# Eight expert tiles of the first round split into two rounds of four, in a convolution and mixture-of-experts block

**Profile.** One profiled execution on the slowest core, in us unless ns is written; L12 is line 12 of the kernel. 1 busy time (PEld: TensorE's weight loads), 2 busy tenths in 40 slices (PEclk: granted clock), 3 DMA queues, 4 the chain that ended last, 5 costly groups with the idle time before them and its releaser, 6 DMA issues.

```text
span 359.6 us, 7572 instructions
## 1 busy us (share of the span) xinstructions
PE 322.7 (90%) x2191; PEld 270.5 (75%) x2191; DVE 240.4 (67%) x812; ACT 172.7 (48%) x359; POOL 219.7 (61%) x255
## 2 busy tenths in 40 slices
PE   1799999999989999999599999999999999998920
PEld 0566666535368888878398899999999999998920
DVE  3488777868667678998447778696455455446744
ACT  2356666554324444333256445456544555546823
POOL 4465544302596976887786474277777777773550
PEclk9999999999999999999979999999999999999985
DMA  7993645584333265919274041223342233229435
GB/s 222 334 240 98 208 165 171 172 298 99 86 95 72 47 130 176 310 52 372 77 242 113 25 115 50 69 83 97 98 111 83 83 87 88 86 67 322 176 104 204
DMA packets 33404, 51.52 MB, mean 143 GB/s; under 512 B 6372, under 2 KB 18296, under 8 KB 32712
## 3 DMA queue, kind: packets, MB, share of 16 engines
q1 hardware_dynamic: 27736, 41.75, 39.1%
q0 software_dynamic: 4320, 8.92, 7.5%
q10 hardware_dynamic: 1312, 0.40, 0.7%
HBM read 28.45 MB, written 19.42 MB: 133 GB/s over the span
## 4 chain that ended last, share of the span: by engine, by line
PE 64%; DVE 17%; DMA 7%; issue 4%; POOL 4%; ACT 2%; SPq 1%; ACTq 1%; POOLq 0%; DVEq 0%
PE psum L1206 16%; PE psum L1190 10%; PE psum L1012 7%; PE psum L1085 5%; PE psum L1183 5%; PE psum L1055 3%; PE psum L1097 3%; PE psum L983 3%; PE psum L959 2%; PE psum L968 2%; PE psum L1175 2%; POOL y_dram L734 2%; DMA xs_dram<-images,idx_dispatch 2%; PE psum L1076 1%; DMA shared<-xs_dram 1%
## 5 line engine op out<-in xcount | busy, mean ns | idle before, releaser
L734 POOL DMA_INDIRECT y_dram<-spec,idx_scatter x71 | 68.8, 970 | 28.8 <-issue 18.3
L704 POOL DMA_INDIRECT xs_dram<-images,idx_dispatch x64 | 62.3, 974 | 32.3 <-issue 17.7
L1206 PE MATMUL psum<-RS,xgt_hl 128*128 x142 | 52.0, 366 | 4.5 <-DVE shared L1671 3.1
L1671 DVE TENSOR_TENSOR shared<-shared,psum 128x384 f32<-128x384 f32 x71 | 38.1, 552 | 21.2 <-ACT shared L895 20.8
L895 ACT ACTIVATE shared<-psum 128x384 f32<-128x384 f32 x71 | 34.3, 488 | 37.0 <-PE psum L1206 36.8
L1206 PE MATMUL psum<-w_hi,xgt_hl 128*128 x142 | 48.8, 344 | 0.0
L1206 PE MATMUL psum<-w_lo,xgt_hl 128*128 x142 | 37.7, 347 | 0.0
L1677 DVE COPY spec<-psum 128x256 f32<-128x256 f32 (+1 forms) x36 | 15.1, 419 | 31.4 <-PE psum L1175 27.1
L631 POOL TENSOR_TENSOR buf<-star 128x512 f32<-128x512 f32 (+1 forms) x8 | 10.2, 1272 | 40.1 <-DVE star L1271 40.1
L1012 PE MATMUL psum<-xp_s,sp 128*64 128x256 f32 x288 | 33.1, 383 | 0.0
L1206 PEld LDWEIGHTS psum<-RS,xgt_hl 128*128 128x128 f32 x142 | 27.4, 193 | 5.6 <-issue 5.6
(11 more groups left out here) (202 smaller groups left out, 702.1 us busy)
## 6 DMA issues: line engine op xcount, KB each, us to landing
shared<-xs_dram SPq DMA_DIRECT2D x71, 65.0 KB, 2.0
w_dram<-shared SPq DMA_DIRECT2D x18, 256.0 KB, 2.1
turned_b<-in_w SPq DMA_DIRECT2D x12, 256.0 KB, 3.7
w_lo<-w_dram SPq DMA_DIRECT2D x2, 1536.0 KB, 8.8
turned_b<-spec SPq DMA_DIRECT2D x8, 256.0 KB, 4.1
rw<-spec SPq DMA_DIRECT2D x8, 256.0 KB, 3.8
images<-y_dram SPq DMA_DIRECT2D x8, 256.0 KB, 4.6
out<-T SPq DMA_DIRECT2D x8, 256.0 KB, 2.0
```

The lines of the kernel that those rows point to most:

```text
L704: pool.indirect_dma_start(xs_dram, bass.IndirectOffsetOnAxis(ap=idx_dispatch[:, b, k, t:t + 1], axis=0), XR[:, 2 * b + t // 4, t % 4, :], ...
L734: pool.indirect_dma_start(y_dram, bass.IndirectOffsetOnAxis(ap=idx_scatter[:, j:j + 1], axis=0), yo[:, b * P:b * P + P], None).then_inc(S[ ...
L1206: mm = pe.matmul(h[:, 0:HID], xgt[j // 2 % 2][xs][:, j % 2 * P:j % 2 * P + P], w_hl[ws][:, cols], start=(n == 0), stop=(n == 2))
L1671: dve.tensor_tensor(hid[j // 2 % 2][j % 2], silu[j % 2], p_h3[j % 2][:, 0:HID], ALU.mult).then_inc(S["f_hid"], 1)
```

**Timings so far.**

- Median of three runs: 364.11 us (362.25 to 364.9)
- Profiled execution: 361.32 us, span 359.6 us
- Mean granted TensorE clock: 0.975
- PE busy: 322.7 us (90% of the span)
- VectorE, ScalarE, GpSimd busy: 67%, 48%, 61%
- Chain that ended last: PE 64%, DVE 17%, DMA 7%, issue 4%, POOL 4%

**Reference program.**

```python
x = x + conv_block(ln_c(x))              # pointwise, star activation, filters in the Fourier domain, pointwise
t = to_tokens(x)                         # 4096 tokens of 128
def ffn(x):                              # on ln_t(t)
    weights, indices = top_k(x @ gate_w.T, 2)
    weights = softmax(weights)
    combine = zeros((N, E)).at[arange(N)[:, None], indices].add(weights)
    for e in range(8):
        h = silu(x @ w1[e].T) * (x @ w3[e].T)      # 384 hidden
        out = out + combine[:, e:e + 1] * (h @ w2[e].T)
    return out
t = t + ffn(ln_t(t))
```

**Modification.** Round 0 (eight tiles, after all eight token tiles of batch 0) becomes two rounds of four tiles, the first of which needs the dispatches of only six token tiles. `transpose_x(0)` is issued ahead of the last projection. An expert word holds four tiles in place of eight. The table of round 1 is finished after `x_low(0)`, that of round 2 in steps 0 and 1, and the later tables keep their steps. The Silu table probe of ScalarE moves behind `x_high(0)`. The sync engine issues the loads of tiles 0 to 3, then that of `w2`, then the rest. The last two loads of `x` share a semaphore.

```diff
+PACK = 4
-FIRST = (0, 8, 16, 24, 40, 72)
+FIRST = (0, 4, 8, 16, 24, 40, 72)
+PARTS = (6, 4)
...
         def round_for(batch, t):
-            return batch if batch == 0 or batch == 1 and t < B_TILES // 2 else batch + 1
+            return 2 * batch + (t >= PARTS[batch]) if batch < 2 else batch + 2
...
             def first_of_round(r):
                 sp.wait_ge(S["q_tables"], r + 1)
-                sp.wait_ge(S[f"d_out{r}"], 16 * (B_TILES if r in (1, 2) else 2 * B_TILES))
+                sp.wait_ge(S[f"d_out{r}"], 32 * ((PARTS[0], B_TILES - PARTS[0], PARTS[1], B_TILES - PARTS[1], B_TILES, B_TILES)[r]))
...
-            for j in range(BUFS):
+            for j in range(FIRST[1]):
                 load(j)
             sp.wait_ge(S["b_cross"], 2 * PAIRS)
             sp.dma_start(w2s, io["w2"]).then_inc(S["w2_in"], 16)
-            for j in range(BUFS, RUN_TILES):
+            for j in range(FIRST[1], RUN_TILES):
...
-            act.activation(table_probe[:, :], mhalf[:, 0:1], ACT.Silu)
...
-            for q in range(2):
-                x_high(q).then_inc(S["f_act"], 1)
+            x_high(0).then_inc(S["f_act"], 1)
+            act.activation(table_probe[:, :], mhalf[:, 0:1], ACT.Silu)
+            x_high(1).then_inc(S["f_act"], 1)
...
             def rank(batch):
-                blocks = B_TILES + 1 + (batch == 1)
+                blocks = B_TILES + 1 + (batch < 2)
...
-                    upto = blocks if t < B_TILES // 2 else B_TILES + 1
+                    upto = blocks if batch < 2 and t < PARTS[batch] else B_TILES + 1
...
-            project(PAIRS - 1, 1)
...
             def hidden(j):
-                if j % BUFS == 0:
-                    word = pe.snap(word_reg, min_val=0, max_val=E ** BUFS - 1)
-                    expert.update({j + k: (word // E ** k) % E for k in range(BUFS)})
+                if j % PACK == 0:
+                    word = pe.snap(word_reg, min_val=0, max_val=E ** PACK - 1)
+                    expert.update({j + k: (word // E ** k) % E for k in range(PACK)})
...
-                if j % BUFS == BUFS - 1 and j + 1 < RUN_TILES:
+                if j % PACK == PACK - 1 and j + 1 < RUN_TILES:
                     pe.wait_ge(S["q_tables"], round_of(j + 1) + 1)
-                    pe.reg_load(word_reg, tile_experts[0:1, j // BUFS + 1:j // BUFS + 2])
+                    pe.reg_load(word_reg, tile_experts[0:1, j // PACK + 1:j // PACK + 2])
...
             transpose_x(0).then_inc(S["f_pe"], 1)
+            project(PAIRS - 1, 1)
...
                 if i == 7:
                     table_numbers(1)
-                    table_rows(1)
...
                 if q == 0:
+                    table_rows(1)
                     residual(PAIRS - 1, 1)
...
+                if p == 0:
+                    table_numbers(2)
                 if p == 1:
+                    table_rows(2)
                     dve.wait_ge(S["b_logit"], PAIRS - 2)
                     choose_best(2)
...
                 if p == 3:
                     place_rest(2)
-                    table_numbers(2)
+                    table_numbers(3)
                 if p == 4:
-                    table_rows(2)
+                    table_rows(3)
```

More of the change, by code:

```diff
@@ L224, in metaformer @@
         idx_scatter = sb("idx_scatter", [P, FIRST[-1]], U32)
-        tile_experts = sb("tile_experts", [1, FIRST[-1] // BUFS], I32)
+        tile_experts = sb("tile_experts", [1, FIRST[-1] // PACK], I32)
         tile_rows = sb("tile_rows", [1, FIRST[-1]], I32)
@@ L333, in metaformer @@
         q_total = [q_total_all[:, r * E:(r + 1) * E] for r in range(ROUNDS)]
-        q_used, q_have, q_wordf = ql2(3 * E), ql2(E), ql2(32 // BUFS)
+        q_used, q_have, q_wordf = ql2(3 * E), ql2(E), ql2(32 // PACK)
         q_power = ql2(32)
@@ L364, in metaformer @@
         S = {n: ctx.enter_context(nc.semaphore(n)) for n in (
-            "ident_in consts_in tab_in x_in0 x_in1 x_in2 x_in3 route_in raw_in0 raw_in1 split_hi split_lo high_out0 high_out1 low_out0 low_out1 w2_in w_hi_in w_lo_in pad_zero coef_zero mhalf_set coef_ps "
+            "ident_in consts_in tab_in x_in0 x_in1 x_in2 route_in raw_in0 raw_in1 split_hi split_lo high_out0 high_out1 low_out0 low_out1 w2_in w_hi_in w_lo_in pad_zero coef_zero mhalf_set coef_ps "
             "coef_hi coef_lo coef_in a_stats a_aggr a_eps a_rstd a_norm a_tr a_xl wp_in wp_hi wp_lo a_xc a_xp a_pw a_conv a_rw1 a_relu_s "
@@ L370, in metaformer @@
             "b_gate b_logit q_slots q_iota q_token q_tri q_dve q_ready q_exp_done q_count q_rank q_mixed q_place "
-            "q_tables d_out0 d_out1 d_out2 d_out3 d_out4 pad_far pad_in f_pe f_act f_dve f_h f_silu f_hid f_ht "
+            "q_tables d_out0 d_out1 d_out2 d_out3 d_out4 d_out5 pad_far pad_in f_pe f_act f_dve f_h f_silu f_hid f_ht "
             "rs_zero k_zero w_zero r_cat c_weighed c_weighed_b c_sum c_done out_sent").split()}
@@ L450, in _ @@
                 sp.dma_start(T[:, 4 * i0:4 * i1, :].rearrange("p (i q) c -> p i (q c)", q=4), x_pairs[:, i0:i1, :])\
-                    .then_inc(S[f"x_in{c}"], 16)
+                    .then_inc(S[f"x_in{min(c, 2)}"], 16)
             def load_piece(n):
@@ L670, in _ @@
             pool.memset(q_used, 0.0).then_inc(S["q_iota"], 1)
-            for b in range(BUFS):
-                pool.memset(q_power[:, b::BUFS], float(E ** b)).then_inc(S["q_iota"], 1)
+            for b in range(PACK):
+                pool.memset(q_power[:, b::PACK], float(E ** b)).then_inc(S["q_iota"], 1)
             fold_rows(PAIRS - 1, 1)
@@ L1380, in phase_a @@
                     if isinstance(i, int) and i == 1:
-                        for c in (2, 3):
-                            dve.wait_ge(S[f"x_in{c}"], 16)
+                        dve.wait_ge(S["x_in2"], 32)
                     stats("a", i + 2, u)
@@ L1521, in place_slots @@
                 ranks = rank_at(batch, n + 2)
-                if batch == 1:
-                    then(dve.tensor_copy(q_total[1], ranks[:, n + 1, :]))
+                if batch < 2:
+                    then(dve.tensor_copy(q_total[2 * batch], ranks[:, n + 1, :]))
                 then(dve.tensor_copy(q_total[round_for(batch, n)], ranks[:, n, :]))
@@ L1589, in table_experts @@
                                               in1=q_power[0:1, 0:n], op0=ALU.min, op1=ALU.mult))
-                then(dve.tensor_reduce(q_wordf[0:1, 0:n // BUFS], q_digit[0:1, 0:n].rearrange("p (n b) -> p n b", b=BUFS),
+                then(dve.tensor_reduce(q_wordf[0:1, 0:n // PACK], q_digit[0:1, 0:n].rearrange("p (n b) -> p n b", b=PACK),
                                        AX.X, ALU.add))
-                then(dve.tensor_copy(tile_experts[0:1, FIRST[r] // BUFS:FIRST[r + 1] // BUFS], q_wordf[0:1, 0:n // BUFS]))
+                then(dve.tensor_copy(tile_experts[0:1, FIRST[r] // PACK:FIRST[r + 1] // PACK], q_wordf[0:1, 0:n // PACK]))
                 then(dve.tensor_scalar(number, number, -1.0, float(E), ALU.mult, ALU.add))
@@ L1634, in phase_b @@
                 if i in (3, 5):
-                    dve.wait_ge(S["q_iota"], 5 + BUFS)
+                    dve.wait_ge(S["q_iota"], 5 + PACK)
                     dve.wait_ge(S["b_logit"], i - 1)
@@ L1724, in _ @@
                     place_rest(2)
-                    table_numbers(2)
+                    table_numbers(3)
                 if p == 4:
-                    table_rows(2)
+                    table_rows(3)
                 if p == 5:
-                    table_numbers(3)
+                    table_numbers(4)
                 if p == 6:
-                    table_rows(3)
+                    table_rows(4)
                 if p == 7:
@@ L1740, in _ @@
                 if p == 10:
-                    table_ends(4)
+                    table_ends(5)
                 if p == 11:
-                    table_experts(4)
+                    table_experts(5)
                 if p == 12:
-                    table_rows(4)
+                    table_rows(5)
                 if p == 13:
```

**After the run.** Change in run time: +0.8%.

| | before | after |
|---|---|---|
| Median | 362.54 us (12 runs) | 365.92 us (12 runs, 363.95 to 368.76) |
| Ratio, 95% interval | | 1.008 (1.0061 to 1.01) |
| Profiled execution | 361.32 us, span 359.6 us | 366.31 us, span 364.6 us |
| PE busy, mean granted clock | 322.7 us, 0.975 | 324.1 us, 0.972 |

The kernel is slower by 3.4 us, 0.8%. The page of the changed kernel begins as follows; PE has hardly more work, so most of the loss is waiting and clock.

A forecast was written before the change was run, and what follows sets the result against it. PE was taken to bound the expert stage nearly throughout; early gains are nearly all taken back at round 2's 24th dispatch, leaving about -1.6 us, partly lost if the clock drops: 362.8 us, range 360.3 to 365.4.

The forecast's parts named there:

- The first hidden products start at about 175 to 176 instead of 179.: Start of expert stage: round 0 starts four dispatches sooner, first tiles turn ahead of the projection; removes about 3.5 us idle.
- The five microseconds that four fewer dispatches seemed to give: Start of round 0: four dispatches sooner, about 5 us at one per 1.27 us.
- The half clock goes, worth perhaps 2.5 us.: After the first hidden product PE ran about 5 us at half clock; the earlier start removes perhaps 2.5 us of it.
- w2 may stall PE by 1 to 2 us near 178, to be hidden in the wait for round 2.: Load of w2 moves ahead of tiles 4 to 7, may stall PE 1 to 2 us near 178.
- the step that judged it free: Turn of tiles 8 and 9: PE comes there at about 189 and waits; nearly all earlier gain is taken back.
- Round 2 is bounded by the 24th dispatch, which the change doesn't hasten.: Tiles 8 to 15 still need 24 dispatches; before, the 24th starts at 185.68 and the loads leave at 189.45.
- no wait of GpSimd changes: GpSimd issues the 24 dispatches in the same order, at the same pace, with no wait that the change shortens.
- Tiles 8 and 9 land 1.6 us sooner because w2 no longer shares the engines.: w2's 1.5 MB no longer share DMA engines between 181 and 188; turn done by 191.5 instead of 193.1, about -1.6 us.
- The sum's 3.1 us: Round 2: the 24th dispatch lands 3.1 us after its start, as the sixteenth did, so loads leave at 188.8.
- The sum: Forecast total at the turn of tiles 8 and 9: about -1.6 us, partly lost if the wait there lowers the clock again.
- The other side: Waits near 178 and 189 each bring half clock, 2.5 us apiece: about 366.5 us; slower by over 1% given 0.05.

**Why the prediction failed.**

**The main cause.** The change issues the load of w2 (1.5 MB, 7.3 us to landing) ahead of the loads of tiles 4 to 7 on one queue, and TensorE stands 2.0 us for tiles 4 and 5. Put back behind them, alone, it took the changed kernel from 365.9 to 363.5 us; moved forward alone, in the kernel before, it cost 2.2 us (364.7 against 362.5). Much of the loss appears only at the join, 150 us later, where results are awaited in step 31: with that wait moved a step later in both kernels their distance shrank from 3.4 to 1.6 us. The two gains overlap: with both edits the changed kernel took 362.5 us, as long as the kernel before and 0.5 us above the kernel before with the same join.

How the lost time travels can be read from the traces, one for each kernel, in us from the first dispatch:

| kernel | turn of tiles 8 and 9 | turn of tiles 68 and 69 | turn of tile 70, behind the join | end |
|---|---|---|---|---|
| before | 47.7 | 182.9 | 188.9 | 214.5 |
| before, join later | 47.7 | 183.1 | 187.4 | 213.8 |
| before, w2 early | 50.1 | 184.9 | 190.6 | 216.9 |
| changed | 48.4 | 183.3 | 191.5 | 217.5 |
| changed, join later | 49.4 | 184.1 | 188.4 | 215.4 |
| changed, w2 put back | 48.0 | 183.1 | 189.0 | 214.6 |
| changed, both | 48.2 | 183.0 | 187.3 | 214.0 |

The two traces of the changed kernel whose start is the same code differ by 1.0 us at tiles 8 and 9, so a single difference below that shows nothing. With that said, in the kernels that keep the join where it was, putting w2 back shows little ahead of the join (0.2 us at tiles 68 and 69) and 2.5 us behind it. In the changed kernel GpSimd's last dispatch came at 112.9 us and its last scatter ahead of the join's loads at 176.1, against 112.2 and 175.4 before, and ScalarE had the first results 1.0 us later than before, while TensorE came only 0.4 us later. So the wait there grew.

There is a second way from the late load to a late start. Tiles 8 to 15 are loaded once VectorE has written their table, which the change moves behind the first steps. With TensorE standing for tiles 4 and 5 the table was written at 191.9 us, the queue waited 1.6 us for it, and the loads left 45.5 us after the first dispatch in place of 44.4. With w2 put back that wait was gone and they left at 44.8. Leaving the table where it was, with w2 early, was not tried, so its share is not shown.

A tile's load issued at 180.20, behind w2, took 5.0 us to land by the chain of waits, one issued at 181.9 took 3.9 us, where loads with nothing in front took 1.8 to 2.0. The Trainium skill, "DMA: Bandwidth & Descriptors", section "Two DMAs through the same engine are not ordered", says that within one queue of one DMA engine descriptors start in order but are pipelined. The trace agrees with the order: the small load lands at 185.2, behind w2 at 184.7. It doesn't show how far the two overlapped.

**Point by point.**

- *The first hidden products start at about 175 to 176 instead of 179.* Missed. Counted from the first dispatch they came at 33.75 us and before at 33.98, 0.2 us sooner. The five microseconds that four fewer dispatches seemed to give shrank to two, since the twelfth dispatch, in the chain of waits, took 5.39 us to land, where the sixteenth took 2.36 before; the engines were then full (DMA share 1.00 from 166 to 168, 0.97 and 1.01 in the next two stretches of two). That the load of the expert weights, under way from 164.35 for 9.2 us, held the dispatch up is an inference; no run moved it. The other two microseconds went to the projection, which stands behind the turn of tiles 0 and 1 and ran in 3.33 us at half clock instead of 2.05.
- *The half clock goes, worth perhaps 2.5 us.* Half right: 3.41 us at 0.5 instead of 6.83. It comes earlier, over the projection, behind the wait for tile 0. Nor is the whole difference the change's: the kernel before with only the join moved, whose start is the same code, also had 3.41 us in its trace.
- *w2 may stall PE by 1 to 2 us near 178, to be hidden in the wait for round 2.* The mechanism and the size (2.02 us, at 183 to 185) were right. What failed is the step that judged it free: it took PE to come to the turn of tiles 8 and 9 early, at about 189, and to wait there. PE began that turn 0.7 us later than before, with no wait ahead of it to hide anything in, because the hidden products had not started earlier and because VectorE's table of round 2 (187.05 to 189.66) stood ahead of its products and cost 1.08 us more.
- *Round 2 is bounded by the 24th dispatch, which the change doesn't hasten.* Right as a ceiling, but in the changed kernel another bound ended last: the queue waited 1.6 us for VectorE's table of round 2 once the dispatches had landed, a wait that the forecast had at nothing. With w2 put back alone, TensorE stood 1.0 us for tile 8, and the time was that of the kernel before, not less. That no wait of GpSimd changes was wrong by 0.4 us: the later projection makes it wait 0.61 us for the last statistics, and the 24th dispatch comes 41.05 us after the first in place of 40.61. With the projection put back ahead of the turn it came at 40.63 again, but the time stayed at 366.4 us, for TensorE then waited 2.9 us behind w2, and the queue 4.2 us for that table.
- *Tiles 8 and 9 land 1.6 us sooner because w2 no longer shares the engines.* The first half came true, and nothing was won by it. The 24th dispatch landed 2.3 us after its start in the changed kernel, against 3.25 before and 2.9 with w2 put back, where w2 was again under way. But the loads from tile 8 left 1.1 us later than before, held by the table. The sum's 3.1 us is the time from a dispatch to the loads: the sixteenth itself had landed after 2.4.
- *The sum ended at the start of the stage.* It left out the join. There the wait grew from 1.47 to 2.02 us, and in the trace a stretch of 3.41 us at half clock followed, which the kernel before did not have; the step took 2.2 us more. How many of the twelve runs had that half clock is not known, as one trace was taken. Their mean granted clocks don't tell either: four runs were at 0.975 or 0.976, against 0.972 or 0.973 in the others, and these four took 365.8 to 368.8 us, the others 364.0 to 366.3. The two kernels with a later join put what the join adds to the loss at about 1.8 us on average (3.4 less 1.6).
- *The other side.* The case named, two waits with half clock behind them and 366.5 us, was the one that came, at other places: one for tile 0 over the projection, one at the join. The price was near, at other places than those it was worked out for, so this is in part luck; and the case was held too unlikely. The measured time lies 0.5 us above the range.

Left open: what makes the last 0.5 us, if it is real (the intervals leave room for there being no such rest); how the loss divides between the stall behind w2 and the later table; and how often the clock falls at the join. With w2 put back TensorE waited 1.31 us there and kept its clock, in one trace. Splitting the round with w2 put back and the projection also ahead of the turn was not tried.

**What to carry to other kernels.**

When a round is split so that its first part can be loaded early, look at what else stands on the issuing queue between the parts: a large load whose data is needed two steps later may stand where small loads are needed at once. Look as well at the tables that release the loads of the next part: one that moves behind the first steps is late whenever these are. A stall counts as hidden only if the engine is shown to come early to the next wait; work out its arrival with the same care as the bound itself. And follow a changed start to every later place where one engine waits for another's results, since a wait longer by half a microsecond can cost the clock as well.

**What the runs showed of the hardware.**

- A standstill of TensorE of about 2 us in mid-stage was enough to halve the granted clock once: after 2.02 us it fell at 334.17, 1.5 us after TensorE had resumed, for 3.41 us. After standstills of 1.47, 1.31 and 1.15 us at the same place, in three other kernels, it stayed at full speed, and so it did in one trace after 2.51 us (the kernel with the projection put back). So one trace doesn't tell whether a kernel pays for it.
- The start of one program varies: with the same code, the first dispatch began between 145.07 and 147.65 us. That is of the size of the spread between runs of one kernel (before: 362.24 to 364.9 us). Differences of under 1% between two traces are read from a common later event.
- Loads of 65 KB issued behind one of 1.5 MB on the same queue, while it was under way, took 3.9 us to land in the changed kernel, 4.3 and 5.3 in the one with a later join, and 6.0 and 6.6 in the kernel before with w2 early; with nothing large ahead 1.8 to 2.2 us.
